# A graph network on one core: logits by narrow products, rings of row buffers, and gathers that alternate with add pairs

**Profiler page.** One profiled execution on the slowest core, in us unless ns is written; L12 is line 12 of the kernel. 1 busy time (PEld: TensorE's weight loads), 2 busy tenths in 40 slices (PEclk: granted clock), 3 DMA queues, 4 the chain that ended last, 5 costly groups with the idle time before them and its releaser, 6 DMA issues. The chain is left out here.

```text
span 6004.9 us, 89299 instructions
## 1 busy us (share of the span) xinstructions
PE 4181.5 (70%) x25979; PEld 3413.2 (57%) x25979; DVE 3982.6 (66%) x12437; ACT 3729.3 (62%) x9030; POOL 3340.4 (56%) x2430
## 2 busy tenths in 40 slices
PE   2777777688888865777777877777878487742222
PEld 2666666577777753666666666666656366632211
DVE  5888888577777756888888776666767477631111
ACT  3777777589888864666676676767867454420000
POOL 4666666022267517777777245555555355557777
PEclk9888888799999985787787888888989777765555
DMA  5777787156577642444444344444545498843332
GB/s 131 213 208 201 205 213 191 52 152 173 153 168 163 159 144 66 115 114 118 107 114 125 101 120 113 113 100 114 126 100 119 100 240 224 218 128 79 78 80 71
DMA packets 710632, 826.75 MB, mean 138 GB/s; under 512 B 215123, under 2 KB 551197, under 8 KB 710148
## 3 DMA queue, kind: packets, MB, share of 16 engines
q1 hardware_dynamic: 478706, 707.58, 42.9%
q0 software_dynamic: 230944, 113.34, 10.8%
q10 hardware_dynamic: 498, 0.11, 0.0%
HBM read 450.88 MB, written 371.83 MB: 137 GB/s over the span
## 5 line engine op out<-in xcount | busy, mean ns | idle before, releaser
L1737 POOL DMA_INDIRECT back_sums<-D_bs,D_idx x200 | 405.2, 2026 | 523.9 <-DMA back_sums<-D_bs,D_idx 476.1
L711 POOL DMA_INDIRECT slot_of<-slot_v,once_i x200 | 252.0, 1260 | 419.8 <-DMA slot_of<-slot_v,once_i 360.6
L509 ACT ACTIVATE D_h<-xl,D_off,D_sm 125x128 f32<-125x128 f32 x1200 | 478.5, 496 | 0.6 <-DVE D_off L491 0.5
L711 POOL DMA_INDIRECT out<-E_x4S,E_outs x200 | 291.7, 1459 | 284.6 <-DVE E_x4S L1994 157.5
L799 PE MATMUL F_carry<-F_pu,run_ends 125*9 125x129 f32 x400 | 88.8, 415 | 419.2 <-DMA F_pu<-proj,slot_s 419.2
L2068 DVE TENSOR_SCALAR F_rc<-F_run_total 125x8 f32<-125x8 f32 x25 | 4.8, 191 | 540.8 <-ACT F_run_total L842 540.8
L706 POOL DMA_INDIRECT slot_s<-slot_of,src_i x200 | 320.6, 1603 | 62.0 <-issue 60.7
L706 POOL DMA_INDIRECT C_pu<-proj,slot_s x200 | 254.4, 1272 | 177.4 <-DVE C_run_kept L1581 123.4
L509 ACT ACTIVATE A_h<-A_xg,shift,scale 125x128 f32<-125x128 f32 x800 | 318.1, 482 | 55.4 <-PE A_gram L521 31.6
L706 POOL DMA_INDIRECT A_xu<-x,src_i x200 | 251.3, 1257 | 154.5 <-DVE A_a0S L1041 97.5
L706 POOL DMA_INDIRECT A_xv<-x,dst_i x200 | 243.6, 1218 | 164.2 <-issue 160.1
(11 more groups left out here) (435 smaller groups left out, 14634.4 us busy)
## 6 DMA issues: line engine op xcount, KB each, us to landing
A_xg<-x SPq DMA_DIRECT2D x100, 448.0 KB
back_sums<-A_zero SPq DMA_DIRECT2D x50, 451.5 KB
D_x<-x SPq DMA_DIRECT2D x50, 448.0 KB
out<-D_final SPq DMA_DIRECT2D x50, 448.0 KB
A_drow<-dst_row SPq DMA_DIRECT2D x25, 492.2 KB
A_srow<-src_row SPq DMA_DIRECT2D x25, 488.3 KB
D_srow<-src_row SPq DMA_DIRECT2D x25, 488.3 KB
E_backD<-back_sums SPq DMA_DIRECT2D x25, 451.5 KB
```

Of the source, the lines that this page charges most:

```text
L509: ins = AC.activation(h[:, j, 0:C], self.u[k].x[:, j, :], ACT.Relu, scale=scale[:, j:j + 1], bias=shift[:, j:j + 1])
L711: return GP.indirect_dma_start(out=table, out_offset=bass.IndirectOffsetOnAxis(ap=index, axis=0), in_=of, in_offset=None, bounds_check=lim ...
L1737: GP.indirect_dma_start(out=back[:, :], in_=bs[:, n, :], in_offset=None, compute_op=ALU.add, out_offset=bass.IndirectOffsetOnAxis(ap=colum ...
```

**Timings so far.**

| | us |
|---|---|
| time before, median of 3 runs | 6038.9 (6037.28 to 6055.85) |
| the profiled execution | 6006.64, its span 6004.9 |
| TensorE, VectorE, ScalarE, GpSimd busy | 4181.5, 3982.6, 3729.3, 3340.4 |
| first and last gather of source rows, C | 2269.6, 3373.1 |
| first gather of source rows, D; last add, D | 3466.2, 4755.8 |
| first and last scatter to out, E | 4802.6, 5339.8 |
| first and last gather, F | 5351.1, 5972.1 |
| a half block (125 x 512) read by VectorE from PSUM, D | 0.692 |
| a full block (125 x 1024) on VectorE, the z sum of C | 1.222 |

**Reference program.**

```python
# layer 1: attention, H = 4 heads of 32 channels; self loops are added to the edges
proj = (x @ W_lin.T).reshape(N, H, C)
z = leaky_relu(proj[src] + proj[dst], negative_slope=0.2)
logits = einsum('ehc,hc->eh', z, att) + reduced[:, None] * W_eb[:, 0][None, :]
mx = segment_max(logits, dst)
e = exp(logits - mx[dst])
attn = e / maximum(segment_sum(e, dst)[dst], 1e-12)
out = segment_sum(attn[:, :, None] * proj[src], dst).reshape(N, H * C) + x @ W_res.T + bias
# layer 2: means over both directions
h = concatenate((feat, mean_over(feat, src, dst), mean_over(feat, dst, src)), axis=1)
rst = relu(h @ W.T)
# layer 3: mean over sources
out = mean_of(feat[src], dst) @ W_l.T + b_l + feat @ W_r.T
```

**Change tried.** In C, the target rows and the sum of source and target rows are turned by TensorE, four tiles at a time in one PSUM bank. VectorE splits each half into its positive and negative part. Narrow products (128 x 4) with the attention vector, scaled by 1 or by the slope 0.2 (and by 2 for the self logit), give both sets of logits in PSUM. Source rows have two buffers, target rows three, and the copy of the target rows on ScalarE goes. The banks for the other matrix products of C go from three to two. In D, each pair of gathers is followed by a pair of adds. In E, the loaded blocks and the blocks to be stored have two buffers, and in F the gathered source rows. The `places` of C and D are renumbered.

```diff
             self.groups = [range(g, min(g + per, J)) for g in range(0, J, per)]
@@ -773,6 +773,10 @@
             self.s_carry, self.s_kept, self.s_sum, self.s_total = s("carry_in_psum"), s("carry_kept"), s("sum_in_psum"), s("sum_kept")
             self.s_tail = s("carry_moved")
...
+            return self.V[i % len(self.V)]
+
         def clear(self):
             return DV.memset(self.kept[:, :], 0.0)
 
...
-        pu, pv = tile("pu", [P, J, C]), tile("pv", [P, J, C])
-        pv_kept = tile("pv_kept", [P, 2 * J, C])
-        z, zs, zf, mixed = (tile(n, [P, J, C]) for n in ("z", "zs", "zf", "mixed"))
+        pu, pv = ([tile(f"{n}{k}", [P, J, C]) for k in range(r)] for n, r in (("pu", 2), ("pv", 3)))
+        z, zf, mixed = (tile(n, [P, J, C]) for n in ("z", "zf", "mixed"))
+        above, below = ({n: tile(m + n, [C, B]) for n in "zv"} for m in ("above_", "below_"))
+        att_col = tile("att_col", [C, 1])
+        att_h = [tile(f"att_h{n}", [C, H]) for n in range(4)]
...
-        l_bank = psum("L")
+        l_bank, z_bank = psum("L"), psum("Z")
         s_con, s_con2, s_set = sem("att_loaded"), sem("eb_loaded"), sem("constants_set")
-        s_pu, s_pv, s_slots = (dma_sem(ctx, "C_" + n) for n in ("src_rows", "dst_rows", "slots_fetched"))
+        s_slots = dma_sem(ctx, "C_slots_fetched")
+        s_pu, s_pv = ([dma_sem(ctx, f"C_{n}{k}") for k in range(r)] for n, r in (("src_rows", 2), ("dst_rows", 3)))
+        s_turned = {n: sem("rows_turned_" + n) for n in "vz"}
+        s_split = {n: sem("signs_split_" + n) for n in "vz"}
+        s_z, s_prod = sem("rows_added"), sem("products_in_psum")
...
-        st = Stage(ctx, "C", tick.units + [uD], period=6, when=[0, 1, 2, 3, 5], banks=3)
+        st = Stage(ctx, "C", tick.units + [uD], period=6, when=[0, 1, 2, 3, 5], banks=2)
...
-                if i > 0:
-                    wait_sw(pool, s_kept, START + i)
+                if i >= 3:
+                    wait_sw(pool, s_x2, START + i - 2)
                 for j in range(J):
-                    gather(pv[:, j, :], proj1[:, :], column(slot_d, i, j)).then_inc(s_pv, 16)
+                    gather(pv[i % 3][:, j, :], proj1[:, :], column(slot_d, i, j)).then_inc(s_pv[i % 3], 16)
...
-                    wait_sw(pool, s_V, START + i)
+                if i >= 2:
+                    wait_sw(pool, s_V, START + i - 1)
                 for j in range(J):
-                    gather(pu[:, j, :], proj1[:, :], column(slot_s, i, j)).then_inc(s_pu, 16)
+                    gather(pu[i % 2][:, j, :], proj1[:, :], column(slot_s, i, j)).then_inc(s_pu[i % 2], 16)
             pipeline(pool, 1, [target_rows, find_slots, source_rows],
-                     places=(1.5, 0.83, 2.17))
+                     places=(1.17, 0.5, 1.83))
...
+            def split_signs(n, half):
+                def do(v, i):
+
+                    v.wait_ge(s_prod, i * 2 + (half - 1 + START))
+                    v.wait_ge(s_turned[n], START + i * 2 + half + 1)
+                    at = slice(half * HALF * P, (half + 1) * HALF * P)
+                    DV.tensor_scalar(above[n][:, at], z_bank[:, 0:HALF * P], 0.0, None, ALU.max)
+                    DV.tensor_scalar(below[n][:, at], z_bank[:, 0:HALF * P], 0.0, None, ALU.min).then_inc(s_split[n], 1)
+                return do
+
+            def add_rows(v, i):
+
+                v.wait_ge(s_turned["z"], START + i * 2)
+                v.wait_ge(s_pv[i % 3], FIRST + (i // 3 + 1) * (16 * J))
+                v.wait_ge(s_pu[i % 2], FIRST + (i // 2 + 1) * (16 * J))
+                DV.tensor_tensor(z[:, :, :], pu[i % 2][:, :, :], pv[i % 3][:, :, :], ALU.add).then_inc(s_z, 1)
+
             def logits(v, i):
 
                 step = ch["logits"].start(v, i)
-                v.wait_ge(s_ls, START + i + 1)
-                v.wait_ge(s_pu, FIRST + i * (16 * J) + 16 * J)
-                step(DV.tensor_tensor(z[:, :, :], pu[:, :, :], kept_rows(i), ALU.add))
-                step(DV.scalar_tensor_tensor(out=z[:, :, :], in0=z[:, :, :], scalar=SLOPE, in1=z[:, :, :],
-                                             op0=ALU.mult, op1=ALU.max))
-                DV.tensor_tensor(ew[:, :, :], reduced[:, i * J:(i + 1) * J].unsqueeze(2).to_broadcast([P, J, H]), e_row, ALU.mult)
-                step(DV.tensor_tensor(z[:, :, :], z[:, :, :], a_row, ALU.mult))
-                step(DV.tensor_reduce(lg[:, :, :], heads(z[:, :, :]), AX.X, ALU.add))
-                DV.tensor_tensor(lg[:, :, :], lg[:, :, :], ew[:, :, :], ALU.add).then_inc(s_lg, 1)
-
-            def self_logits(v, i):
-                step = ch["self"].start(v, i)
-                v.wait_ge(s_kept, START + i + 1)
                 v.wait_ge(s_arg, START + i)
-
-                step(DV.scalar_tensor_tensor(out=zs[:, :, :], in0=kept_rows(i), scalar=SLOPE, in1=kept_rows(i),
-                                             op0=ALU.mult, op1=ALU.max))
-                step(DV.tensor_tensor(zs[:, :, :], zs[:, :, :], a_row, ALU.mult))
-                step(DV.tensor_reduce(ls[:, :, :], heads(zs[:, :, :]), AX.X, ALU.add))
-                DV.scalar_tensor_tensor(out=ls[:, :, :], in0=ls[:, :, :], scalar=2.0, in1=e_row,
-                                        op0=ALU.mult, op1=ALU.add).then_inc(s_ls, 1)
+                step(DV.tensor_tensor(ew[:, :, :], reduced[:, i * J:(i + 1) * J].unsqueeze(2).to_broadcast([P, J, H]), e_row, ALU.mult))
+                v.wait_ge(s_prod, START + i * 2 + 2)
+                DV.tensor_tensor(ls[:, :, :], products(1), e_row, ALU.add)
+                DV.tensor_tensor(lg[:, :, :], products(0), ew[:, :, :], ALU.add).then_inc(s_lg, 1)
...
-                DV.tensor_tensor(heads(V[:, :, 0:C]), heads(pu[:, :, :]), spread(part(ex, 0)), ALU.mult)
+                DV.tensor_tensor(heads(V[:, :, 0:C]), heads(pu[i % 2][:, :, :]), spread(part(ex, 0)), ALU.mult)
...
-                     + [self_logits, logits, maxima, exponents,
+                     + [split_signs("v", 0), split_signs("z", 0), split_signs("v", 1), split_signs("z", 1),
+                        add_rows, logits, maxima, exponents,
                         values, finish],
-                     places=(1.25, 1.14, 1.81, 1.36, 1.19, 1.92, 1.53, 1.42, 2.03, 2.31, 1.86, 1.69, 0.08,
-                             0.47, 0.64, 0.75, 0.97, 1.58))
+                     places=(1.3, 1.11, 1.61, 1.48, 1.39, 1.8, 1.7, 1.57, 1.98, 2.07, 1.93, 1.84, 0.2, 0.34,
+                             0.43, 0.52, 0.25, 0.66, 0.89, 1.02, 1.16, 1.75))
...
-            def keep_pv(a, i):
-                a.wait_ge(s_pv, FIRST + i * (16 * J) + 16 * J)
-                a.wait_ge(s_x2, i + (START - 1))
-                AC.activation(kept_rows(i), pv[:, :, :], ACT.Copy).then_inc(s_kept, 1)
-
...
+            def turn_targets(half):
+                def do(pe, i):
+
+                    pe.wait_ge(s_split["z"], START + i * 2 + half)
+                    pe.wait_ge(s_pv[i % 3], FIRST + (i // 3 + 1) * (16 * J))
+                    for j in range(HALF):
+                        ins = PE_.transpose(z_bank[:, j * P:(j + 1) * P], pv[i % 3][:, half * HALF + j, :], ident[0:P, 0:P])
+                    ins.then_inc(s_turned["v"], 1)
+                return do
+
+            def turn_sums(half):
+                def do(pe, i):
+
+                    pe.wait_ge(s_split["v"], START + i * 2 + half + 1)
+                    pe.wait_ge(s_z, START + i + 1)
+                    for j in range(HALF):
+                        ins = PE_.transpose(z_bank[:, j * P:(j + 1) * P], z[:, half * HALF + j, :], ident[0:P, 0:P])
+                    ins.then_inc(s_turned["z"], 1)
+                return do
+
+            def weigh(half):
+                def do(pe, i):
+                    pe.wait_ge(s_split["z"], START + i * 2 + half + 1)
+                    pe.wait_ge(s_lg, START + i)
+                    pe.wait_ge(s_lgT, START + i * 2)
+                    for j in range(half * HALF, half * HALF + HALF):
+                        for n, of in enumerate("zv"):
+                            to, at = products(n)[:, j, :], slice(j * P, (j + 1) * P)
+                            PE_.matmul(to, above[of][:, at], att_h[2 * n][:, :], start=True, stop=False)
+                            ins = PE_.matmul(to, below[of][:, at], att_h[2 * n + 1][:, :], start=False, stop=True)
+                    ins.then_inc(s_prod, 1)
+                return do
...
             pipeline(pe, st.period, st.tensor()
-                     + [turn_logits(0), turn_logits(1), turn_maxima, carry, runs.sums(0),
+                     + [turn_targets(0), turn_sums(0), turn_targets(1), turn_sums(1),
+                        weigh(0), weigh(1), turn_logits(0), turn_logits(1), turn_maxima, carry, runs.sums(0),
                         runs.sums(1), runs.sums(2)],
-                     places=(1.62, 1.32, 1.85, 1.68, 1.91, 1.74, 2.21, 2.03, 2.44, 2.09, 0.5, 0.56, 0.79, 0.97,
-                             1.15, 1.26, 1.38))
```

(120 more changed lines are left out.)

26 lines of the change are left out of this document (13 added, 13 removed).

**Outcome.** New time over old: 1.0204, so slower.

The changed kernel took 6166.49 us (6156.6 to 6174.18) against 6038.39 before: ratio 1.0204, 95% interval 1.0179 to 1.023. It is 128 us slower; 129 us faster was forecast.

The account below looks back on a forecast made before the run. The prediction took TensorE to become the limit of stage C, GpSimd to be full in D and DMA at 87% in E; +25 - 120 - 30 - 5 = -130 gave 5909 us, predicted as 5910, range 5800 to 6015.

Parts of the forecast that it names:

- the attention stage at 47 us a pass, +25 us: Stage C: TensorE becomes the limit at 46 to 50 us a pass; taken as 47 a pass over 25 passes, +25 us.
- the new work: TensorE in stage C: 16 transposes, 5.0 us a pass, and 32 tiny products, 6 to 10 us, on top of 34.9.
- The expected gain on VectorE: Stage C: seven full VectorE passes over a block become one plus eight half passes, saving only 1.8 us a pass.
- the ring of source rows: Stage C: removes GpSimd's wait for the single buffer of source rows, 5 us a pass.
- The sums stage with alternating gathers and adds: Stage D: gathers between adds cut GpSimd's waits from 20 to 14 us, near 45 us a pass, -120 us.
- The last two stages: Stages E and F: double buffers were forecast to give -30 us in E and -5 us in F.
- the projections: Stage E: DMA engines at 87%, so double buffers win little more than 1 us a pass, -30 us.
- the final sums: Stage F: GpSimd busy 317 of 400 us, most of the rest 0.3 us of issue per transfer; -5 us.
- The slower case: Stage C at 54 us a pass (+200), D's adds waiting as before, E giving 30: about 6200 us; slower had 0.11.

**Why the prediction was wrong.**

**The main cause.** The attention logits were moved to 32 narrow products a pass (128 x 125 loaded, 4 columns streamed). They made TensorE the limit of the attention stage, and its clock fell while they ran: the granted clock of the stage went from 0.78 to 0.67, its pass from 45.9 to 58.8 us. With the same products streaming 128 columns in place of 4, in the same order and with the same waits, the clock was 0.85, the pass 50.3 us, and the kernel took 0.9878 of the time before in place of 1.0204. So 8.6 of the 13.0 us a pass, and 196 of about 325 us for the stage (0.0326 of 6023), are the difference between streaming 4 columns and 128. (That is not the price of the narrow products against none: wide ones raise the clock above that of the kernel before. The changed stage without any products was not run.)

**The mechanism.** One narrow instruction holds TensorE 0.11 us at the full clock (2.4 GHz), 0.22 for a product of two; a 128-column one holds it just as long. In the trace the clock dropped to half (1.2 GHz) in the middle of a row of sixteen such products, with TensorE busy 4.00 us in each of the slices of 4 us before and at the drop, so idle time is not needed for it. Over the stage's 24 passes, 31 of 57 drops came while narrow products ran, and the slow stretches that these began make 676 of some 925 us at half clock; in the kernel before, and with the products made wide, every drop followed idle time, and none came inside the products. The slow clock then holds for the work behind them: of the 8.6 us a pass, 4.2 are the products themselves (11.6 us a pass against 7.4 when wide), the rest is other work. On the kernel before, 32 added products that nobody waits for made it 2.6% slower with 4 columns and 1.1% slower with 128, at clocks of 0.75 and 0.87: the effect needs none of the rest of the change.

The Trainium skill, in "TensorE: Matmul & The Clock Gate", section "The HAM clock gate", says that the clock is set by how busy TensorE has been recently. Read as busy time, that would have the clock rise here, as TensorE went from 77% to 90% busy; this case's traces show it fall to 0.67, and rise to 0.85 only when the same products were wide.

**The step that failed: the attention stage at 47 us a pass, +25 us, at the clock of before or better.** It was right that TensorE would become the limit, and the new work was sized right in sum: 11 to 15 us were forecast on top of 34.9, and the products (11.6 at the fallen clock, where 6 to 10 were forecast) and the transposes (3.2, where 5.0 was taken from their mean length, though lengths of neighbours overlap) make 14.8. But the clock was taken as 0.80 or better. It fell to 0.67, the rest of TensorE's work took some 3 us more, and TensorE came out at 53.0 us a pass. The forecast also took a pass no longer than TensorE's own time, with nothing for idleness, though TensorE idled 10.7 us a pass before; 5.9 remained. Against 47 us forecast, TensorE's own time came out 6.0 us longer, and the idle time adds 5.9, so the stage took 329 us more instead of 25. Even at a clock of 0.85 the pass would have stayed at 50.3 us, 4.4 above the kernel before. Of that, 0.7 us is what two product banks in place of three cost the kernel before when tried alone. The rest goes with 7.5 us more of TensorE (42.7 against 35.2) in a stage that had 10.7 us idle; how it splits between occupancy and the tighter hand-overs was not measured.

**The expected gain on VectorE** came (37.8 to 35.7 us a pass, 1.8 was forecast), and bought nothing: TensorE had become the limit. The same holds for the ring of source rows. GpSimd's 5 us a pass of waiting for a buffer turned into a wait of 18 us a pass for the end of the block.

**The sums stage with alternating gathers and adds** gained what was forecast, 122 us for 120, but partly by luck. The forecast cut GpSimd's wait for earlier adds from 20 to 14 us a pass; it fell to 3.8 (233.2 to 49.4 us in 600). Most of the surplus went to a wait that the forecast did not have, 7.3 us a pass for TensorE's sums to free the row buffer (95.5 us in 600), and is the next limit.

**The last two stages**: -30 forecast and 29 measured for the projections; -5 forecast and 27 measured for the final sums. The latter was mis-sized: the second buffer took about 1.1 us off each of 25 passes, where GpSimd had seemed full with its transfers and their 0.3 us of issue. The trace before had the sign: over the whole stage GpSimd waited 21.9 us, nine times, for a row buffer to come free, and not once after the change.

**The slower case was named**, with TensorE at every step of the logits and 54 us a pass, but given 0.11. It assumed that the sums stage would gain nothing. That stage did gain, but the attention stage outweighed all the gains behind it, since it lost 13 us a pass and not 8. It had no fall of the clock in it either. With that stage put back alone the kernel took 0.9664 of the time before, so the rest of the change together was a gain, 202 us.

**What halving shows.** Without the 16 products of the negative parts the kernel was about 135 us faster than as changed, at a clock of 0.68. The low clock did not follow from the number of narrow products over this range: with half of them the clock still dropped inside a row of them about once a pass.

**What to carry to other kernels.**

In this case a product that loads a full 128 x 125 weight tile to stream 4 columns cost as much TensorE time as one of 128 columns, and rows of sixteen of them brought the clock to half for the work behind them. Before moving work to TensorE, count its weight loads and its streamed columns, and read the granted clock of the stage after; if it has fallen while TensorE is busy without gaps, widen the moving operand as a test, for padding to 128 columns was free here. Whether the vector as the 4-column stationary operand, with the rows streamed, does better was not tried. And do not add up the busy times of groups whose instructions alternate: here that made 15.5 us a pass of 11.6.

**What the runs showed of the hardware.**

The clock fell in a stretch where TensorE had no idle time: slices of 4 us with 4.00 us busy each had a clock of 0.94, 0.91 and 0.50, and the fall came inside a row of 4-column products. The same products padded to 128 columns ran at 1.00 in a slice with 4.00 us busy.

Padding from 4 to 128 columns did not change the spacing of the instructions at the full clock (0.22 us for a pair in both). Instructions with a short load and a long stream (9 columns loaded, 132 streamed) are no closer together; sixteen of them fill 1.89 us, 0.12 each:

```profile
2932.64 1.97 PE L803 MATMUL C_R<-C_V,run_ends 125*9 125x132 f32 x16
2934.53 0.39 PE L804 MATMUL C_R<-C_run_kept,goes_on 9*9 9x132 f32 x2
```

The Trainium skill, "TensorE: Matmul & The Clock Gate", section "Back-to-back issue gap", says that the spacing in a stream of load and multiply pairs is set by both operations. The trace agrees as far as it goes, since neither a long load with a short stream (0.11 us) nor the reverse (0.12 us) is quicker. Whether a float32 instruction that is short in both would be was not measured.
